# Chunks of a grouped scatter and read-back counted in groups instead of rounds

**Profiler page.** The page is one execution under the profiler, slowest core; times in us unless marked ns, Lnnn a source line. Parts: engine busy times, 40 slices in busy tenths (PEclk is TensorE's granted clock), DMA queues, the critical chain, the costliest instruction groups (busy, mean ns, idle before and its releaser), DMA issues.

```text
span 1111.8 us, 22983 instructions
## 1 busy us (share of the span) xinstructions
PE 713.9 (64%) x6015; PEld 526.7 (47%) x6016; DVE 804.2 (72%) x3424; ACT 564.8 (51%) x1772; POOL 767.8 (69%) x825
## 2 busy tenths in 40 slices
PE   1362556728878555558865587366777777069997
PEld 1131234616656323336643366255556556058886
DVE  7684877847887878787888787675677857047787
ACT  4341223736665224456743477145746674158765
POOL 3167777777777777777777777777777777777402
PEclk9999999968887655557975699567888998579999
DMA  9999699998978449799994797856879981189734
GB/s 320 377 380 368 236 382 305 304 340 261 348 220 252 136 133 309 224 285 393 344 322 139 266 301 233 281 173 226 293 211 294 296 243 55 54 322 369 257 127 117
DMA packets 203890, 291.74 MB, mean 262 GB/s; under 512 B 19271, under 2 KB 144422, under 8 KB 203654
## 3 DMA queue, kind: packets, MB, share of 16 engines
q1 hardware_dynamic: 153556, 140.94, 41.2%
q10 hardware_dynamic: 25202, 96.65, 24.3%
q0 software_dynamic: 25024, 52.90, 13.5%
HBM read 158.94 MB, written 131.47 MB: 261 GB/s over the span
## 4 chain that ended last, share of the span: by engine, by line
POOL 29%; DVE 26%; PE 18%; issue 16%; SPq 5%; DVEq 2%; DMA 2%; ACT 0%; POOLq 0%; ACTq 0%
POOL ordered_rows L571 29%; PE psum L923 7%; DVE junk L1157 6%; DVE ring L1001 3%; PE psum L806 3%; DVE chosen L1180 3%; SPq L371 2%; PE psum L834 2%; DVE zed L1189 2%; DVE row_parts L1151 2%; SPq L377 2%; DVE bits L1124 2%; PE psum L883 2%; DMA place_rows<-places 2%; PE psum L829 1%
## 5 line engine op out<-in xcount | busy, mean ns | idle before, releaser
L571 POOL DMA_INDIRECT ordered_rows<-feed,dest x782 | 751.3, 961 | 282.6 <-issue 234.8
L923 PE MATMUL psum<-back,hots 128*128 128x129 f32 x2128 | 321.1, 307 | 61.3 <-DVE hots L1267 54.4
L923 PEld LDWEIGHTS psum<-back,hots 128*128 128x128 f32 x2128 | 285.6, 213 | 98.5 <-issue 95.7
L730 ACT ACTIVATE apart<-lanes,back 128x128 bf16<-128x128 bf16 x504 | 161.3, 389 | 244.7 <-PE psum L923 166.2
L682 ACT ACTIVATE feed<-feed 128x128 f32<-128x128 f32 (+1 forms) x784 | 239.7, 388 | 1.7 <-issue 0.5
L1157 DVE SCALAR_TENSOR_TENSOR junk<-feed,psum 128x128 bf16<-128x128 f32 x784 | 197.4, 279 | 0.8 <-DVE group_rows L1011 0.6
L829 PE MATMUL psum<-base_parts,pick 64*128 64x400 bf16 x196 | 68.6, 441 | 118.9 <-DVE chosen L1180 114.8
L883 PE MATMUL psum<-score_parts,place_hot 128*128 128x50 bf16 x2352 | 94.4, 200 | 77.4 <-issue 47.1
L674 ACT ACTIVATE feed<-leaky 128x8 f32<-128x8 f32 (+2 forms) x98 | 20.4, 208 | 241.9 <-DVE leaky L1194 241.9
L883 PEld LDWEIGHTS psum<-score_parts,place_hot 128*128 128x128 bf16 x2352 | 88.4, 107 | 101.1 <-issue 93.0
L1267 DVE TENSOR_TENSOR hots<-psum,back 128x512 f32<-128x512 f32 (+1 forms) x133 | 94.6, 711 | 43.1 <-DMA back<-ordered_rows 43.1
(11 more groups left out here) (157 smaller groups left out, 700.9 us busy)
## 6 DMA issues: line engine op xcount, KB each, us to landing
back<-ordered_rows ACTq DMA_DIRECT2D x123, 528.0 KB
feed<-in_edge_attr SPq DMA_DIRECT2D x97, 512.0 KB, 6.4
ordered_rows<-empty SPq DMA_DIRECT2D x12, 3696.0 KB, 16.5
ordered_rows<-empty ACTq DMA_DIRECT2D x7, 3696.0 KB, 17.9
place_rows<-places SPq DMA_DIRECT2D x98, 256.0 KB, 6.9
ordered_rows<-feed,dest POOLq DMA_INDIRECT x782
back<-ordered_rows SPq DMA_DIRECT2D x10, 528.0 KB
self_part<-acc ACTq DMA_DIRECT2D x1, 3234.0 KB, 11.1
```

Source lines behind the costliest of these rows:

```text
L571: pool.indirect_dma_start(out=ordered, out_offset=bass.IndirectOffsetOnAxis(ap=dest[:, n:n + 1], axis=0), in_=feed[:, n * ROW:(n + 1) * RO ...
L730: act.activation(apart[:, v * P:(v + 1) * P], lanes[:, :], ACT.Abs, bias=tags[:, u, PLACE:PLACE + 1], scale=-1.0).then_inc(apart_done, 1)
L923: last = pe.matmul(psum[:, bass.ds(outs[u], FEAT + 1)], hots[:, hot_buffer(k) * GT + u, :], back[:, n:n + FEAT + 1], start=False, stop=u = ...
```

**Timings so far.**

| | before |
|---|---|
| time, median of 3 runs | 1114.69 us |
| profiled execution: its time, its span | 1113.6 us, 1111.8 us |
| busy: TensorE, VectorE, ScalarE, GpSimd | 713.9, 804.2, 564.8, 767.8 us |
| mean granted TensorE clock | 0.811 |
| indirect scatters (L571) | 782, busy 751.3 us |
| share of the last chain: GpSimd, VectorE, TensorE | 29, 26, 18% |
| moved by DMA | 291.74 MB |

**Reference program.**

```python
h = jnp.maximum(_layernorm(x, axis=-1), 0.0)
edge_h = jnp.concatenate([h[src], edge_attr_128], axis=1)
edge_m = jnp.einsum('ef,of->eo', edge_h, a)
edge_e = jnp.exp(-jax.nn.leaky_relu(edge_m @ a_2[0], negative_slope=0.2))
e_rowsum = jax.ops.segment_sum(edge_e, src, num_segments=6250)
e_rowsum = jnp.where(e_rowsum == 0.0, 1e-12, e_rowsum)
h_prime = jax.ops.segment_sum(edge_e[:, None] * edge_m, src, num_segments=6250)
out = x + h_prime / e_rowsum[:, None]
```

**Change tried.** The chunks are counted in groups and become 7, 14, 32, 28, 12 and 5 groups, six instead of five, with 14, 21, 39, 35, 19 and 12 steps, 140 instead of 133. A chunk's first step no longer has to fall on a multiple of seven, and the plan is laid out anew. GpSimd's wait for a chunk's fills moves to the chunk's first group. A fill still covers seven steps, one that spans two chunks counts for the earlier, and there are 20 instead of 19. At the head SyncE announces group g + 1 before it waits for the place buffer of the load that follows group g, and no longer issues the third fill; fills 2 to 10 follow a table, the first three of them on ScalarE, and those of chunk 2 spread over two rounds. Feed slots, place buffers and the work of a step are as before.

```diff
-CHUNKS = [2, 4, 4, 3, 1]
-assert sum(CHUNKS) == ROUNDS and RT >= BUCKETS - 1
-FIRST = [sum(CHUNKS[:c]) for c in range(len(CHUNKS))]
-
-STEP_ROUND = [FIRST[c] + c for c in range(len(CHUNKS))]
-STEP_ROUNDS = ROUNDS + len(CHUNKS)
-STEPS = STEP_ROUNDS * RG
-MAXT = max(CHUNKS) * RT
+CHUNKS = [7, 14, 32, 28, 12, 5]
+assert sum(CHUNKS) == GROUPS and RT >= BUCKETS - 1
+FIRST_GROUP = [sum(CHUNKS[:c]) for c in range(len(CHUNKS))]
+END_GROUP = [sum(CHUNKS[:c + 1]) for c in range(len(CHUNKS))]
+
+NSTEPS = [n + RG for n in CHUNKS]
+FIRST_STEP = [sum(NSTEPS[:c]) for c in range(len(CHUNKS))]
+STEPS = sum(NSTEPS)
+UNITS = STEPS // RG
+MAXT = max(CHUNKS) * GT
...
-    ("stats",), ("hots", 0), ("dots", 0, 5), ("count", 0), ("dots", 5, 17), ("base", 0), ("dots", 17, WINDOWS), ("nodes",),
-    ("feed", 0, 2), ("feed", 2, 5), ("table", 0), ("feed", 7, 4, "hots", 1),
-    ("base", 1), ("feed", 11, 3), ("table", 1), ("feed", 14, 7, "self"),
-    ("pairs", 0, 0, 3, 21, 4), ("feed", 33, 4, "hots", 2), ("base", 2), ("feed", 37, 5), ("table", 2), ("feed", 42, 9),
-    ("pairs", 1, 0, 2, 51, 4), ("feed", 59, 4, "hots", 3), ("base", 3), ("feed", 63, 2), ("table", 3),
-    ("pairs", 1, 2, 4, 65, 4), ("feed", 73, 2, "hots", 4), ("base", 4), ("feed", 75, 2), ("table", 4),
-    ("pairs", 1, 4, 5, 77, 2), ("pairs", 2, 0, 4, 79, 4), ("pairs", 2, 4, 5, 95, 3),
-    ("pairs", 3, 0, 4, 98, 0), ("pairs", 4, 0, 2, 98, 0),
+    ("stats",), ("hots", 0), ("dots", 0, 12), ("count", 0), ("dots", 12, 17), ("base", 0), ("dots", 17, WINDOWS), ("nodes",),
+    ("feed", 0, 1), ("feed", 1, 5, "hots", 1), ("base", 1), ("feed", 6, 1), ("feed", 7, 6, "self"), ("table", 0),
+    ("feed", 13, 7, "hots", 2), ("base", 2), ("feed", 20, 1), ("pairs", 0, 0, 14, 21, 4), ("feed", 29, 4), ("table", 1),
+    ("pairs", 1, 0, 21, 33, 4), ("feed", 45, 7, "hots", 3), ("base", 3), ("feed", 52, 1), ("table", 2), ("feed", 53, 12),
+    ("pairs", 2, 0, 21, 65, 4), ("feed", 77, 3, "hots", 4), ("base", 4), ("feed", 80, 1), ("table", 3),
+    ("pairs", 2, 21, 35, 81, 4), ("feed", 89, 3, "hots", 5), ("base", 5), ("pairs", 2, 35, 39, 92, 2), ("table", 4),
+    ("pairs", 3, 0, 7, 94, 4), ("table", 5), ("pairs", 3, 7, 35, 98, 0),
+    ("pairs", 4, 0, 19, 98, 0), ("pairs", 5, 0, 12, 98, 0),
 ]
-
-FIRST_GROUP = [RG * r for r in FIRST]
...
-def stretches(c, r0, r1, g0, per):
-
-    cuts = {r0, r1} | {r for r in (r1 - 1, CHUNKS[c]) if r0 < r < r1}
-    if c == 0 and r0 == 0:
-        cuts.add(r0 + 1)
-    for g in FIRST_GROUP:
-        if per and g0 < g <= g0 + per * (r1 - r0):
-            r = r0 + (g - 1 - g0) // per
+def stretches(c, s0, s1, g0, per):
+
+    whole = (s1 - s0) // RG
+    cuts = {0, whole}
+    for r in range(whole):
+        a, b = s0 + RG * r, s0 + RG * (r + 1)
+        ends = b + FETCH > NSTEPS[c] or (c == 0 and a == 0)
+        if ends or any(per and g0 + per * r < g <= g0 + per * (r + 1) for g in FIRST_GROUP):
             cuts |= {r, r + 1}
     cuts = sorted(cuts)
-    return list(zip(cuts, cuts[1:]))
-
-
-def run_pairs(engine, c, r0, r1, g0, per, step):
+    return list(zip(cuts, cuts[1:])), whole
+
+
+def run_pairs(engine, c, s0, s1, g0, per, step):
 
     after = {(j + 1) * RG // per - 1: j for j in range(per)}
-    for lo, hi in stretches(c, r0, r1, g0, per):
+    runs, whole = stretches(c, s0, s1, g0, per)
+    for lo, hi in runs:
         def body(r):
-            for k in range(RG):
-                if k in after:
-                    at = g0 + per * (lo - r0) + after[k]
-                    step(c, r, k, g0 - per * r0 + per * r + after[k], chunk_of(at + 1))
+            for j in range(RG):
+                at = FIRST_STEP[c] + s0 + j
+                which = s0 + RG * r + j, at % RG, r + at // RG, j < RG - 1
+                if j in after:
+                    step(c, *which, g0 + per * r + after[j], chunk_of(g0 + per * lo + after[j] + 1))
                 else:
-                    step(c, r, k, None, None)
+                    step(c, *which, None, None)
         if hi - lo == 1:
             body(lo)
         else:
             with engine.Fori(lo, hi) as r:
                 body(r)
+    left = s1 - s0 - RG * whole
+    if left:
+        after = {(j + 1) * left // per - 1: j for j in range(per)} if whole == 0 else {}
+        for j in range(left):
+            at = FIRST_STEP[c] + s0 + RG * whole + j
+            which = s0 + RG * whole + j, at % RG, at // RG, j < left - 1
+            g = g0 + after[j] if j in after else None
+            step(c, *which, g, None if g is None else chunk_of(g + 1))
...
-        FILL_AHEAD = 8
-        fill_chunk = [c for c in range(len(CHUNKS)) for _ in range(CHUNKS[c] + 1)]
-
-        HEAD_FILLS, EARLY_FILLS = 2, range(CHUNKS[0] + 1, STEP_ROUND[2])
-        for c in range(1, len(CHUNKS)):
-            for r in range(FIRST[c], FIRST[c] + CHUNKS[c]):
-                assert r >= ROUNDS - 2 or r + FILL_AHEAD >= STEP_ROUND[c] + CHUNKS[c] + 1
+        FILL_AHEAD, HEAD_FILLS = 8, 2
+        fill_chunk = [max(c for c in range(len(CHUNKS)) if FIRST_STEP[c] <= RG * u) for u in range(UNITS)]
+        fill_at = {(0, 3): 2, (0, 5): 3, (0, 6): 4, (1, 1): 5, (1, 3): 6, (1, 5): 7, (2, 0): 8, (2, 2): 9, (2, 4): 10}
+        assert fill_chunk[HEAD_FILLS] == 1 and list(fill_at.values()) == list(range(HEAD_FILLS, 3 + FILL_AHEAD))
+        for u in range(3 + FILL_AHEAD, UNITS):
+            assert RG * (u - FILL_AHEAD) <= FIRST_GROUP[fill_chunk[u]] and u - FILL_AHEAD < ROUNDS - 2
...
-            def pass_on(r, k, first, last=False):
-
-                g = r * RG + k
+            def announce(r, k):
+
                 sp.wait_ge(load_sem[k], 16 * (r + 1))
                 sp.wait_ge(place_sem[k], 16 * (r + 1))
                 sp.sem_inc(landed, 1)
-                if last and k + AHEAD >= RG:
-                    return
-                if not first or k + AHEAD >= PLACE_BUFS:
-
-                    sp.wait_ge(place_hot_done, g + AHEAD - PLACE_BUFS + 1)
-                load_places(g + AHEAD, (k + AHEAD) % RG)
-
-            for fills in range(HEAD_FILLS, CHUNKS[0] + 1):
-                fill(fills, 0)
-            pass_on(0, 0, True)
-            fills = EARLY_FILLS[-1] + 1
+
+            def next_places(r, k):
+
+                sp.wait_ge(place_hot_done, r * RG + k + AHEAD - PLACE_BUFS + 1)
+                load_places(r * RG + k + AHEAD, (k + AHEAD) % RG)
+
+            announce(0, 0)
+            load_places(AHEAD, AHEAD)
+            announce(0, 1)
             for k in range(2, RG):
                 load(k, k, k)
             load(RG, RG, 0)
-            for k in range(1, RG):
-                pass_on(0, k, True)
-                load(RG + k, RG + k, k)
+            for g in range(1, RG + LEAD):
+                if g + 1 < RG + LEAD:
+                    announce((g + 1) // RG, (g + 1) % RG)
+                next_places(g // RG, g % RG)
+                if g < RG:
+                    load(RG + g, RG + g, g)
 
             def pass_ahead(r, k):
 
-                k = k + LEAD
-                pass_on(r + k // RG, k % RG, False, last=isinstance(r, int) and r + k // RG == ROUNDS - 1)
-
-            for k in range(LEAD):
-                pass_on(1, k, False)
-            for k in range(RG):
-                sp.wait_ge(scattered[k], 16 * GT)
-                load(2 * RG + k, k, k)
-                pass_ahead(1, k)
-                if fills < FILL_AHEAD + 2:
-                    fill(fills, fill_chunk[fills])
-                    fills += 1
-            assert fills == FILL_AHEAD + 2 and ROUNDS - 3 + FILL_AHEAD >= STEP_ROUNDS - 1
-            def later_round(r, c):
-
-                if c is not None:
-                    fill(r + FILL_AHEAD, c)
+                r, k = r + (k + LEAD) // RG, (k + LEAD) % RG
+                announce(r, k)
+                if not isinstance(r, int) or r * RG + k + AHEAD < GROUPS:
+                    next_places(r, k)
+
+            def later_round(r):
+
                 for k in range(RG):
+                    if not isinstance(r, int):
+                        if k == 0:
+                            fill(r + FILL_AHEAD, c)
+                    elif (r, k) in fill_at:
+                        fill(fill_at[r, k], fill_chunk[fill_at[r, k]])
+                    elif k == 0 and 3 <= r < UNITS - FILL_AHEAD:
+                        fill(r + FILL_AHEAD, fill_chunk[r + FILL_AHEAD])
                     sp.wait_ge(scattered[k], 16 * GT * r)
                     load((r + 1) * RG + k, ((r + 1) % 2) * RG + k, k)
                     pass_ahead(r, k)
 
+            for r in range(1, 3):
+                later_round(r)
             for c in [*range(1, len(CHUNKS)), None]:
-                rounds = [r for r in range(2, ROUNDS - 2) if (fill_chunk + [None] * FILL_AHEAD)[r + FILL_AHEAD] == c]
-                if len(rounds) < 3:
+                rounds = [r for r in range(3, ROUNDS - 2) if (fill_chunk + [None] * FILL_AHEAD)[r + FILL_AHEAD] == c]
+                if len(rounds) < 3 or c is None:
                     for r in rounds:
```

(140 more changed lines are left out.)

**Forecast.** The prediction took GpSimd's indirect scatters to bound the kernel. From 1114.7 us it subtracted 5.0 us for the tail, 2 for an earlier start and 3 for gaps, giving 1104.7 us, range 1098.5 to 1112.

**Outcome.** Slower: a run takes 1.5% more time than it did.

The changed kernel takes 1130.63 us (median of 4 runs, 1129.93 to 1132.35), the kernel before 1114.43 us beside it: 1.0148 times as long, interval 1.0131 to 1.0166. It is 16 us slower; the forecast was a gain of 10 us.

A forecast was written before the change was run, and what follows sets the result against it.

The forecast's parts named there:

- Scattering sets the time, and the change gives some of it back: GpSimd's scatters, 50.5 to 1042.4 us: they set the kernel's time; the change moves only head, gaps (about 5 us) and tail.
- 2 us at the start: Head: fewer one-hots before group 0, one fill leaving the queues and an earlier announcement start scattering 2 us earlier.
- 3 us of gaps: Between GpSimd's scatters: of only about 5 us of gaps, the change removes 3 us.
- the earlier announcement: Head: group 1 is announced before later groups' loads are issued; counted within the head's gain, with no size of its own.
- Two steps fewer in the last chunk, 12 instead of 14: Tail, after the last scatter: five groups need 12 steps instead of 14, at 2.5 us a step, saving 5.0 us.
- The 19 steps of the chunk of 12 groups take 45 us at 2.4 us each: Chunk ahead of the last: its steps end 3 to 4 us after the last scatter, just before the last chunk's data.
- The 28 steps left of the chunk of 28 groups are done in time for the small chunk to start some 6 us after its own last scatter: After feeding ends: 28 steps, 67 us, partly absorbed by an idle stretch, so the next chunk's steps are not held up.
- The stretch without a matmul from 950 to 975 us: TensorE's idle time before the change, around 950 to 975 us: claimed to absorb part of the 28 steps' 67 us.
- the way to a slower kernel: After feeding ends at 945 us: 28 + 19 + 12 steps run back to back, kernel 1118 us; slower given 0.08.

The follow-up runs named there:

- run 21: Not a label, part of "was run 21 more times": repeats of the kernel before, nothing changed; medians 1114.1 and 1114.2 us.

**Why the prediction was wrong.**

The prediction was 1104.7 us, 10 us faster than before. The changed kernel took 1130.6 us, 16 us slower than the 1114.4 us beside it.

**The main cause.** A branch in VectorE's program, nearly unused before, made the steps of the chunk ahead of the last half as long again, and cost 19 us at the end of the kernel. That chunk was cut from 21 to 12 groups. Each chunk is sorted into the same 50 windows, so its 19 steps of 8 tiles have to pass 50 windows, 2.6 a step on average, where 28 steps passed them before. In 12 of the 19 a step reached past the three windows of the first PSUM bank, and VectorE took the branch that adds two more banks (958 ns) and clears them (973 ns). The kernel before took it in none of the steps of its last two chunks. With the 553 ns for the first bank, 570 ns for clearing it and 684 ns for the one-hots that is 3.74 us of VectorE a step, against 2.3 us that TensorE needs. VectorE in the changed kernel, in order of time (start, us, then line and operation):

```profile
1014.46 0.95 DVE L1236 TENSOR_TENSOR acc<-acc,psum  x1
1015.49 0.97 DVE L1238 COPY psum<-psum 128x774 f32 x1
1016.37 0.55 DVE L1241 TENSOR_TENSOR acc<-acc,psum  x1
1017.13 0.57 DVE L1262 COPY psum<-psum 128x387 f32 x1 [0.21 <-DVE acc L1241]
1017.61 0.68 DVE L1272 TENSOR_TENSOR hots<-psum,back 128x512 f32<-128x512 f32 x1
1018.28 0.96 DVE L1236 TENSOR_TENSOR acc<-acc,psum  x1
```

The adds of two steps, at 1014.46 and 1018.28 us, start 3.82 us apart, and VectorE is busy nearly all the time between. With only this branch left out in that chunk, and with it sums that the result needs, the kernel took 1111.1 instead of 1130.6 us and the 19 steps 44 instead of 64 us. With chunks of 20 and 20 groups instead of 28 and 12, the same 140 steps and nothing left out, it took 1117.5 us, and neither chunk of 20 took the branch once.

The Trainium skill, VectorE: DVE Perf Modes, section The perf-mode tier table, has a `tensor_tensor` with an operand in PSUM at its 1x rate, which is one element a cycle, and the page's clock of 0.96 GHz makes a cycle 1.04 ns. The trace of the two adds agrees: 387 elements took 553 ns here and 774 took 958 ns, 1.05 ns for each more.

**Scattering sets the time, and the change gives some of it back: right, too small.** Forecast were 2 us at the start and 3 us of gaps. The first scatter came 6.7 us earlier and the last 9.1 us. The start was mis-sized because the first scatter waits for a serial chain, and every piece of it that the smaller chunk shortens comes off. The one-hots of the first chunk took VectorE 3.1 instead of 6.0 us, and TensorE's sums over them, which VectorE waits for, 2.5 instead of 4.9 us. Of VectorE's dot products of nodes the new plan puts 5 instead of 12 behind those sums, 1.5 us less at 0.21 us each. The first group's place one-hots, next on the chain, so began at 36.2 instead of 42.8 us. The gaps were 2.4 us and not 3, and GpSimd waited 0.3 us in all for a fill. With the old chunks and plan in the new code, which leaves the earlier announcement, scattering ran from 51.6 to 1042.9 us, so that part, which the forecast had counted on, brought nothing there. Scattering also stopped setting the end: the last scatter had started 39 us before the last chunk's first matmuls.

**Two steps fewer in the last chunk, 12 instead of 14: right.** From the end of the chunk ahead's last add to the end of its own, the last chunk took 34.5 us before and 29.5 after, the 5.0 us that were forecast.

**The 19 steps of the chunk of 12 groups take 45 us at 2.4 us each: the step that failed.** They took 64.3 us, 3.4 us each. The 2.4 us came from a chunk of 21 groups, whose steps cover fewer windows. That measured cost was right and didn't carry over: the cost of a step depends on the windows in it, and that on the size of the chunk. The branch stands in the code, and dividing the 50 windows by the 19 steps would have raised the question.

**The 28 steps left of the chunk of 28 groups are done in time for the small chunk to start some 6 us after its own last scatter: this failed too.** That scatter started at 985.3 us, but the 28 steps ran until 1008.7 us, with TensorE busy 63.4 of the last 63.7 us. The stretch without a matmul from 950 to 975 us absorbed them only in part: the last group was fed at 936 us, and behind it came 61 adds of steps instead of 43. With the branch left out, the last chunk's first add was done 23.7 us after the start of the last scatter, instead of the 11.1 us of the kernel before: 12.6 us of queue. So even then the kernel, at 1111.1 us, gained 3 us and not 10. The prediction had named this queue as the way to a slower kernel: all the steps left run back to back from the end of feeding, and the kernel takes 1118 us. It had the end of feeding at 945 us, where it was 936 us, and gave slower a chance of 0.08. Doing more steps while groups are fed won 6.0 us by itself, with feeding ending 10.5 us later, and 7.5 us with the branch left out, where the kernel took 1103.6 us.

**The sum as it came out**, for the end of the steps: 9.1 us earlier by scattering, 4.9 us by two steps fewer (first to last add of the last chunk, 26.5 instead of 31.4 us), 12.6 us later by the queue and 19.0 us by the branch (1102.5 against 1083.5 us with it left out); together 17.6 us later, as measured between the profiles. The first two were forecast as 10 us and came to 14; the other two were put at nothing and came to 31.6 us.

**What to carry to other kernels.**

Shrinking the last piece of a pipeline moves the limit to the piece ahead of it, so cost that one too, with its own shape: a cost per step that is read from a large piece doesn't hold for a small one where every piece carries the same fixed set of bins. Look in the code for what is done only sometimes (a branch taken 7 times in 133 steps) and ask how often the change will take it. When work is moved into an idle stretch, add up everything that is then queued behind it and compare its end with the moment when the next input is ready.

**What the runs showed of the hardware that wasn't expected.**

The mean granted clock of TensorE said nothing about the time while GpSimd set the pace. The kernel before was run 21 more times: 16 times its mean clock was 0.73 to 0.74 of full speed and 5 times 0.80 to 0.81, and the medians were 1114.1 and 1114.2 us.

In the chunk limited by VectorE the granted clock was below its upper level of 2.4 GHz for part of the time: 0.82 and 0.83 in two windows of 10 us, in each of which TensorE was busy 7 us, and 0.66 in a third, where it was busy 7.6 us. With more steps done earlier the same 19 steps ran at 1.00 throughout, with TensorE busy 41.6 of 62.5 us, and took 1.8 us less than the 64.3 us. So what lowered the clock isn't shown, and it isn't what made these steps long.
